# One half-layer of a pipelined retention stack: where the normalisation, the transpose and the copy of the half three behind stand in the queues of three engines

## The edit

In the steps in which unit h-3 exists, its mid norm stands ahead of the masking of the state, the variances and the weighing of the gates on DVE (it stood behind them); its transpose on PE stands ahead of the projections (it stood behind them); its copy on ACT stands ahead of the copy of values and the silu of the gates (it stood behind them). No instruction is added, removed or changed in size.

```diff
@@ tensor engine, half_layer
                 fill(h, 1)
+                if Dm:
+                    turn_mid(h - 3)
                 if A:
                     project(h)
-                if Dm:
-                    turn_mid(h - 3)
                 fill(h, 2)
@@ scalar engine, half_layer
                 fill(h, 1)
+                if Dm:
+                    turned_mid(h - 3)
                 if first:
                     values_gates(h)
-                if Dm:
-                    turned_mid(h - 3)
                 fill(h, 2)
@@ vector engine, half_layer
                 fill(h, 0)
+                if Dm:
+                    normalise_mid(h - 3)
                 if B:
                     mask_state(h - 1)
                 if C:
                     variances(h - 2)
                     weigh_gates(h - 2)
-                if Dm:
-                    normalise_mid(h - 3)
                 fill(h, 1)
```

## The computation

```python
xn = _layernorm(x, axis=-1)
x = x + _L1_attn_ref(xn, ...) + _L1_ffn_ref(xn, ...)

# _L1_attn_ref, B, S = 32 sequences of 256 tokens, D = 128, L = 4, H = 8 heads of 16
for i in range(L):
    Yr = _retention(_layer_norm(X, ln_scale, ln_bias), Wq[i], Wk[i], Wv[i], Wg[i], Wo[i], gn_scale[i], gn_bias[i], Dm, cos, sin) + X
    X = jax.nn.gelu(_layer_norm(Yr, ln_scale, ln_bias) @ W1[i]) @ W2[i] + Yr
```

## The kernel as it stood

| | |
|---|---|
| time, median of 3 | 399.7 us (399.69 to 412.44) |
| the profiled execution | 399.35 us |
| span of its slowest core | 397.5 us (all cores: 394.8 to 397.5) |
| mean granted TensorE clock of the cores | 0.976 to 0.991 of full |
| busy: PE, DVE, ACT, POOL | 363.4 us (91%), 281.6 (71%), 210.0 (53%), 155.1 (39%) |
| matrix products of the projections, L782 | 128 of 385 ns mean |
| transposes and their copies in a step | two of 128x128 on PE, one 128x256 copy on ACT |

### One profiled run, no edit

The page is one execution under the profiler, slowest core; times in us unless marked ns, Lnnn a source line. Parts: engine busy times, 40 slices in busy tenths (PEclk is TensorE's granted clock), DMA queues, the critical chain, the costliest instruction groups (busy, mean ns, idle before and its releaser), DMA issues.

```text
span 397.5 us, 8499 instructions; the slowest of 8 cores (394.8 to 397.5 us)
## 1 busy us (share of the span) xinstructions
PE 363.4 (91%) x3188; PEld 279.1 (70%) x3188; DVE 281.6 (71%) x860; ACT 210.0 (53%) x388; POOL 155.1 (39%) x181
## 2 busy tenths in 40 slices
PE   6979978989999889898899999999999999999984
PEld 2657757656787655577687777778767877787774
DVE  3566997435799812677678887787778877787754
ACT  3445325755531287343166567745675567656552
POOL 4401540001120000154556666655675576564340
PEclk9889989999999999999699999999999999999999
DMA  7996000000000000000000000000000000000000
GB/s 202 316 343 214 2 0 2 3 2 0 2 0 2 2 0 3 0 2 2 2 2 0 2 2 2 0 2 2 2 0 2 2 0 2 2 1 16 15 1 28
DMA packets 3769, 11.73 MB, mean 30 GB/s; under 512 B 272, under 2 KB 2576, under 8 KB 3472
## 3 DMA queue, kind: packets, MB, share of 16 engines
q1 hardware_dynamic: 3728, 11.18, 8.9%
HBM read 10.66 MB, written 0.52 MB: 28 GB/s over the span
## 4 chain that ended last, share of the span: by engine, by line
PE 29%; DVE 20%; issue 4%; ACT 4%; POOL 1%; POOLq 0%; DVEq 0%
DVE Pr L1473 7%; PE ps L782 6%; PE ps L565 5%; PE ps L855 4%; PE ps L809 4%; DVE st L1229 3%; PE ps L553 2%; PE ps L792 2%; DVE xh L1238 2%; ACT hT L1016 2%; DVE acc L1396 1%; DVE hf L1387 1%; DVE mv L1233 1%; PE ps L557 1%; PE ps L820 1%
## 5 line engine op out<-in xcount | busy, mean ns | idle before, releaser
L565 PEld LDWEIGHTS ps<-s_ffn,hf 128*128 128x128 f32 x544 | 69.1, 195 | 16.8 <-issue 10.7
L565 PE MATMUL ps<-s_ffn,hf 128*128 128x128 f32 x544 | 74.8, 282 | 5.5 <-DVE acc L1308 1.9
L1116 POOL TENSOR_TENSOR ln_v<-mv,s_start 128x2 f32<-128x2 f32 x40 | 7.9, 197 | 143.1 <-DVE mv L1233 142.3
L1162 POOL TENSOR_TENSOR rr<-rv,s_start 128x16 f32<-128x16 f32 x16 | 46.3, 2895 | 29.9 <-DVE rv L1488 29.9
L557 PE MATMUL ps<-xnT_high,up_high 128*128 128x512 f32 x88 | 45.2, 513 | 5.7 <-DVE acc L1308 3.2
L1473 DVE TENSOR_TENSOR Pr<-ps,s_attn 128x512 f32<-128x512 f32 x64 | 39.7, 683 | 14.6 <-PE ps L809 14.6
L923 ACT ACTIVATE hf<-ps 128x512 f32<-128x512 f32 x32 | 19.0, 596 | 45.1 <-PE ps L559 44.9
L1043 ACT ACT_TABLE_LOAD x32 | 41.1, 1283 | 1.3 <-PEq L1645 0.7
L559 PE MATMUL ps<-xnT_high,low_ffn 128*128 128x512 f32 x88 | 35.7, 406 | 0.0
L558 PE MATMUL ps<-xnT_low,up_high 128*128 128x512 f32 x88 | 35.5, 404 | 0.0
L782 PE MATMUL ps<-s_attn,hT 128*128 128x256 f32 x128 | 31.0, 385 | 0.0
(11 more groups left out here) (147 smaller groups left out, 771.1 us busy)
## 6 DMA issues: line engine op xcount, KB each, us to landing
s_attn<-w_attn SPq DMA_DIRECT2D x1, 3402.0 KB, 21.8
s_ffn<-w_ffn SPq DMA_DIRECT2D x1, 2944.0 KB, 30.1
s_ffn<-w_ffn SPq DMA_DIRECT2D x2, 768.0 KB, 10.5
s_attn<-w_attn SPq DMA_DIRECT2D x1, 580.5 KB, 6.4
x_in<-x SPq DMA_DIRECT2D x2, 256.0 KB, 10.2
s_ffn<-w_ffn SPq DMA_DIRECT2D x2, 256.0 KB, 4.7
out<-R SPq DMA_DIRECT2D x4, 128.0 KB, 1.8
xh<-w_fold SPq DMA_DIRECT2D x1, 320.0 KB, 12.2
```

What stands on the lines that cost most here:

```text
L565: last = mm(dst[:, i * P:(i + 1) * P], lhs[j][:, k * P:(k + 1) * P], rhs_blocks[j], start=(j == 0), stop=(j == n - 1))
L1162: G.tensor_tensor(rr[:, :], rv[:, :], W["minus_half"][:, :], ALU.pow).then_inc(var_root, 1)
```

## Measured

Change in run time: -1.7%.

| | before | after |
|---|---|---|
| time, median | 399.7 us | 392.7 us (391.9 to 393.3) |
| ratio to before, 95% interval | | 0.9834 (0.9812 to 0.9856) |
| span, slowest core | 397.5 us | 390.4 us (all cores: 387.4 to 390.4) |
| mean granted TensorE clock of the cores | 0.976 to 0.991 | 0.976 to 0.994 |

Some executions show a lower granted clock on the cores of one die and take some per cent longer; the times here and in the experiments are medians of the others.

A forecast was written before the change was run, and what follows sets the result against it. It took PE as nearly full in the retention steps, so only its waits could shrink: 1.6 us in six steps plus 1.6 us behind the last projection, 3.2 us, less returns 2.7 us, giving 397.0 us (394.6 to 399.9 us).

The forecast's parts named there:

- The hidden product's wait for the copy is what can go; the norm fits the 0.59 us in which DVE stood idle ahead of the masking of the state.: Steady steps: up to twelve waits for the mid copy go, 3.2 us at most; the norm takes 0.59 us on DVE.
- The wait is worth 0.26 us a step.: Hidden product in steady steps: 0.26 us gained in each of six steps, 1.6 us together, nothing in the others.
- In the steps without an expert piece ahead of the projections the earlier transpose costs what the copy gives back.: Before these projections: waiting for the norm and a dearer first transpose cost 0.1 to 0.3 us, cancelling the gain.
- Behind the last projection 1.6 us come from the norm's earlier place.: PE's open waits of 0.89 and 1.38 us shrink by some 0.6 and 1.0 us, together 1.6 us.
- Some of the sum returns in later waits.: Of 3.2 us some returns, as the variances move back by up to 1 us behind the last projection, leaving 2.7 us.
- The way to the other side: DVE late at the norm, and TensorE standing before the projections.: PE stands 0.5 us before projections in each of 13 steps, giving 406 us; chance 0.02 for slower by over 2%.
- the sum of 2.7 us: Whole kernel: 1.6 us from six steady steps and 1.6 us behind the last projection, less what returns in later waits.

## Looking back

### Why the prediction missed, and what the time was made of

The main cause: in every retention step with a unit three behind, TensorE's hidden product (the first of the feed-forward pair) stood waiting until ScalarE had copied its input, which it did only behind the copy of the values and the silu of the gates. The change puts that copy where TensorE is busy with the projections, and the wait is gone. With the order of all engines left as it was and only this wait taken away (the product fed from the copy of the unit before, which lay ready) the kernel took 392.5 us against 398.8, and its mean steps had the lengths of the changed kernel's, 12.11 and 12.62 us, where the kernel before had 12.53 and 13.10 (without and with an expert piece ahead of the projections). Eleven such steps are 4.9 us; with those before and behind them thirteen give 5.7 us, and 0.9 to 1.0 us comes from the last steps.

Point by point:

- *The hidden product's wait for the copy is what can go; the norm fits the 0.59 us in which DVE stood idle ahead of the masking of the state.* Right. The norm sits in that hole, and the weight loads' wait for the copy fell from 6.9 to 0.8 us.
- *The wait is worth 0.26 us a step.* Mis-sized: 0.42 to 0.48 us in the mean. The figure was the idle time that the matmuls' rows charge. It starts at the drawn end of the matmul before, 0.39 us behind its start, though the next may start 0.23 us behind it: the product lost 0.42 us there. In seven of the thirteen steps a shorter matmul stands ahead of the product, some 0.22 to 0.26 us were lost, and the rows list no wait at all, since they leave out what is shorter than 0.15 us. And in all steps the figure leaves out that the product that began behind a wait had the scores start 1.06 us after it and not 0.96. The sum of the two losses is 0.32 to 0.36 us in seven steps and 0.52 to 0.56 us in six, and that is what the steady steps of the kernel without the wait gained. Both were in the trace: the weight loads' rows charged 6.9 us in 15 waits where the matmuls' had 1.6 us in 6. The Trainium skill, "TensorE: Matmul & The Clock Gate", section "Step-by-step: what each phase is for", has the drain of one matmul overlap the fill of the next, so that a matmul on its own costs more than one in a stream. By that rule the product should be longer behind a wait, and the trace agrees: 1.13 against 1.02 us.
- *In the steps without an expert piece ahead of the projections the earlier transpose costs what the copy gives back.* This is the step that failed most: six steps were counted as nothing, and they gained 0.41 us each in the mean against 0.48 in the others. The transpose does push the projections back, from 1.09 to 1.46 us after the start of the step. But it has left its old place behind them, and part of the new place is time in which the weight loads waited for the projections' own input (1.1 us in 6 waits before; with the change the list has none). With the transpose in its old place and no wait for the copy these steps took 12.11 us, with it in the new one 12.12: its place costs nothing in the mean. The cost that was feared is there in three of the six, in which VectorE runs an expert piece ahead of the norm: the transpose waited 0.17 us for the norm, and these steps gained 0.23 us where the other three gained 0.60. But against the kernel without the wait it is 0.08 us and not the 0.1 to 0.3 us estimated, and the other three win 0.09 us back. It costs only when the copy still has to queue: with the norm and the transpose moved and ScalarE left as it was the kernel took 402.0 us against 399.2, since the copies of values and gates then came 0.2 to 0.3 us later and the hidden product with them.
- *Behind the last projection 1.6 us come from the norm's earlier place.* Right in kind, too large: with the last steps alone put back the kernel took 394.0 us against 392.7, and the stretch from the last step with projections on was 1.0 us longer. The open waits of 0.89 and 1.38 us became none and 0.81 us, which is 1.46 us, so about a third returned in later waits. With the norm moved alone the kernel took 398.5 us against 399.2, all of it there.
- *Some of the sum returns in later waits.* In the steady steps it did not: 0.41 us won at the scores were 0.41 us at the end of the step. Behind the last projection it did, by the third just named.
- *The way to the other side: DVE late at the norm, and TensorE standing before the projections.* It is real, but only with DVE in its old order: then the kernel took 414.5 us against 398.8, and TensorE waited 20.3 us for the norm.

So the sum of 2.7 us should have been 5.7 + 1.0 us: thirteen steps and not six, 0.44 us in the mean and not 0.26.

The three moves are not terms of a sum. ScalarE's alone is worth 4.0 us (395.2 against 399.2 us): its copy then waits for the transpose behind the projections and hides most of the wait. The transpose's move needs both others: without ScalarE's the kernel is 2.8 us slower than before (402.0 against 399.2 us), without DVE's some 16 us (414.5 against 398.8 us).

### What to carry to other kernels

A wait of a pipelined engine is priced by the distance between starts, with and without the wait, on both sides of it; the idle time in the rows, counted from drawn ends, showed 0.26 us in six steps and nothing in seven, where 0.42 to 0.48 us a step were to be had in the mean, and the weight loads' waits, 6.1 us in these thirteen steps for 5.7 us gained, came nearer. The price of a wait is best measured by taking away what makes it: feed the waiting instruction from something ready, and leave every order as it is. Where the steps differ in what stands ahead of the wait, price each kind by itself. When one item is moved forward in several queues, test the moves alone: one may be worth little or even cost, until the move behind it lets its result be used.

### What the runs showed of the hardware that was not expected

Busy time of TensorE's matmuls hardly tells the speed here. The windows of 210 to 350 us on the slowest core, before and then after (length, busy us and instructions of PE, PEld, DVE, ACT, POOL, granted clock, DMA share, GB/s):

```profile
210.00:350.00 140.00, 134.51 (x1273) 107.57 (x1274) 111.16 (x349) 87.90 (x179) 88.43 (x99) 1.00 0.01 1
```

```profile
210.00:350.00 140.00, 136.04 (x1314) 111.80 (x1303) 116.79 (x365) 91.19 (x187) 90.43 (x103) 1.00 0.01 2
```

The steps became 3.5% shorter (eleven of them took 140.7 and then 135.8 us). The matmuls' busy time rose by 1.1% (134.5 to 136.0 us of 140), that of the weight loads by 3.9% (107.6 to 111.8 us). By the matmul row PE had 5.5 us of idle time in these 140 us before, about 0.5 us a step, with every other wait in it, and a single wait gave 0.44. Over the same eleven steps, the mean of the cores, the 4.9 us gained are 1.7 us less idle time (5.6 to 3.9 us) and 3.1 us less busy time (135.1 to 132.0 us) of the same matmuls: most of what was gained had been drawn as work. The Trainium skill, "Perfetto Trace Analysis", section "Identifying the Most-Contended Engine", calls the matmul busy share a poor measure of how close a kernel is to its limit and names the busy share of the weight loads as one of two better ones; this pair of windows agrees, 3.9% against 1.1% for 3.5% shorter steps. The page's reason is that pipelined instructions look smaller in a trace; here a matmul ahead of a wait looked larger, 0.39 us where the next could start 0.23 us behind it.
